# A fused pre-norm transformer layer on eight cores: output projection weights loaded after attention instead of partly during its last head, and result stores issued from ScalarE instead of SyncE

## The chip, the cores and the metric

The kernel runs on all eight cores of one Trainium2 chip, each with its own part of the work and no exchange between them. The metric is device time in microseconds of the slowest core. A core has TensorE (PE in the profile: matrix products into the eight PSUM banks), VectorE (DVE), ScalarE (ACT), GpSimd (POOL) and SyncE (SP). POOL here only issues DMAs; SP too.

## What is computed

One layer: x plus causal attention of layernorm(x), and that plus a gated feed-forward network of its layernorm. Batch 4, sequence 2048, width 2048, 16 heads of 128, hidden width 8192.

```python
def _L0_attn_ref(x, wq, wk, wv, wo):
    q = split_heads(x @ wq.T)
    k = split_heads(x @ wk.T)
    v = split_heads(x @ wv.T)
    scores = jnp.einsum('bhqd,bhkd->bhqk', q, k) / jnp.sqrt(jnp.asarray(HEAD_DIM, dtype=x.dtype))
    scores = jnp.where(causal[None, None, :, :], scores, neg_inf)
    attn = jax.nn.softmax(scores, axis=-1)
    out = jnp.einsum('bhqk,bhkd->bhqd', attn, v)
    return out.transpose(0, 2, 1, 3).reshape(B, S, D_MODEL) @ wo.T

def _L0_ffn_ref(x, w_gate, w_up, w_down):
    gated = jax.nn.silu(x @ w_gate.T) * (x @ w_up.T)
    return gated @ w_down.T

x = x + _L0_attn_ref(_layernorm(x), wq, wk, wv, wo)
x = x + _L0_ffn_ref(_layernorm(x), w_gate, w_up, w_down)
```

## The kernel before

Each core has one batch entry and half of its query rows: eight row tiles of 128 ("slots"), 1024 rows in all. It computes keys and values for all 2048 rows of its entry, so pairs of cores repeat that part. Inputs and weights lie in HBM as float32. A weight load issued from POOL casts them to bfloat16 on the way into SBUF; x, the intermediate x2 and the result are moved as float32 by plain DMAs.

The program runs in phases:

1. Layer norm of x, transposes of it, and the query projection of all heads.
2. For each of 16 heads: key and value projections (L394, L414), scores, exponentials (L459), transposed and scaled probabilities (L513, evicted at L522 and L526), the product with the values (L535), and the cast of the head's result into o_fm (L547).
3. Output projection (emit_wo_slot, L632). For each slot, 16 weight tiles woT[of] of 128x2048, four products of 512 columns each, accumulated over the 16 tiles in four banks. All 16 tiles are loaded once and stay for the eight slots. The epilogue (emit_wo_epilogue) adds x (tile xot) on VectorE into x2t (L644), stores x2t to the HBM scratch x2s (L651), and normalises it: a reduction on VectorE (L252), Square, Ln and Exp on ACT (L256, L259, L262), scaling on VectorE (L266). The normalised rows are transposed on TensorE one by one (emit_h2T, L613) and cast by ACT (L617), for two slots at a time, one round later. x2t, xot and h2tm have two buffers each.
4. Gate and up projections over 64 hidden tiles (L717, L728), silu on ACT (L739), product on VectorE (L746).
5. Down projection (L802) in four quarters of 512 output columns. A quarter takes 64 hidden tiles times eight row tiles, and fills all eight banks. At its end VectorE adds x2r, the residual read back from x2s (emit_x2r_dma, L778), into osb (L816), and osb is stored to the output (L821). x2r and osb have two buffers each, so the add of row tile tt + 2 waits for the load of its x2r, which waits for the add of tt, and for the store of osb of tt to land. TensorE's next quarter needs the banks one by one (dbank_free).

**What sets the order.** Nothing is scheduled: the code is written out in order, and each engine runs its own list strictly in that order. Class Plan keeps a count for each semaphore; Plan.do puts the waits ahead of the instruction on the same engine, so an instruction that waits holds up all behind it on that engine, DMA issues included. Plan.dma takes its semaphore in turn out of a group ("wld": four for weights, "ld": four for loads, "st": two for stores) and waits until the transfer before it on the same semaphore has landed. So at most four weight loads are in flight, and at most two stores. P.join() gives waits for everything issued so far; j_p2 is the one between attention and the output projection.

**The memory of woT.** woT lies at bytes 49792 to 115328 of each partition. Tiles 0 to 7 end at 82560 and overlie the second half of h1_fm, the normalised input of the key and value projections. Tiles 8 to 15 overlie q_all, which the scores of the last head still read. vbuf_free is the last product of the value projection of the last head. The loads of the first eight tiles wait for it, the ninth for j_p2:

```python
wo_dma_tok[of] = P.dma("gpsimd", lambda e, of=of: e.dma_start(
    out=sb["woT"][:, of, :], in_=dr["wo"][of, :, :]),
    [vbuf_free] if of < 8 else (j_p2 if of == 8 else []), "wld")
```

The first product of slot 0 waits for j_p2 too, and the first product of each tile for its load.

Of the kernel before, what the change touches and what calls it, by code (L numbers as in the profile page):

```python
# [178 lines left out]
def build_nc(phases=5):  # L179
# [21 lines left out]
    with es:  # L201
        for name, (off, shape, dt) in SB.items():
            sb[name] = nc.alloc_sbuf_tensor_at(name, shape, dt, offset=off)
        psA = es.enter_context(nc.psum_tensor("psA", [128, 1024], F32))
        psB = es.enter_context(nc.psum_tensor("psB", [128, 1024], F32))
        psC = es.enter_context(nc.psum_tensor("psC", [128, 512], F32))
        psD = es.enter_context(nc.psum_tensor("psD", [128, 512], F32))
        psE = es.enter_context(nc.psum_tensor("psE", [128, 512], F32))
        psF = es.enter_context(nc.psum_tensor("psF", [128, 512], F32))
        sbank = {"A0": (psA, 0), "A1": (psA, 512), "B0": (psB, 0),  # L210
                 "B1": (psB, 512), "C": (psC, 0), "D": (psD, 0),
                 "E": (psE, 0), "F": (psF, 0)}

        for nm, owner in (("pe", "tensor"), ("dve", "vector"), ("act", "scalar")):
            P.add_sem(nm, es.enter_context(nc.semaphore(nm)), owner)
        for g, n in DMA_GROUPS.items():
            owner = "gpsimd" if g == "wld" else "sync"
            for i in range(n):
                nm = "%s%d" % (g, i)
                P.add_sem(nm, es.enter_context(nc.semaphore(nm)), owner)  # L220

        emit_program(nc, P, sb, sbank, dr, phases)

        with nc.Block() as block:
            for eng in ENGINES:
                fns = P.ops[eng]
                getattr(block, eng)(lambda e, fns=fns: [f(e) for f in fns])
# [3 lines left out]
def emit_program(nc, P, sb, sbank, dr, phases=5):  # L231
# [3 lines left out]
    def bk(name, lo=0, hi=512):  # L235
        t, base = sbank[name]
        return t[:, base + lo: base + hi]
# [9 lines left out]
    def emit_ln(xt_ap, dst_ap, par, pre_waits, trash_ap):  # L247
        neg = stats[:, C_NEG + par: C_NEG + par + 1]
        aux = stats[:, C_AUX + par: C_AUX + par + 1]
        aux2 = stats[:, C_AUX2 + par: C_AUX2 + par + 1]  # L250
        inv = stats[:, C_INV + par: C_INV + par + 1]
        t_red = P.do("vector", lambda e: e.tensor_reduce(aux, xt_ap, AXX, AOP.add),  # L252
                     waits=pre_waits, inc="dve")
        t_nm = P.do("vector", lambda e: e.tensor_scalar(neg, aux, -1.0 / D, None, AOP.mult),
                    waits=[t_red], inc="dve")
        t_sq = P.do("scalar", lambda e: e.activation(trash_ap, xt_ap, AF.Square,  # L256
                                                     bias=neg, scale=1.0, accum_out=aux),
                    waits=[t_nm, t_eps], inc="act")
        t_ln = P.do("scalar", lambda e: e.activation(aux2, aux, AF.Ln,  # L259
                                                     bias=stats[:, C_EPS:C_EPS + 1], scale=1.0 / D),  # L260
                    waits=[t_sq], inc="act")
        t_inv = P.do("scalar", lambda e: e.activation(inv, aux2, AF.Exp, scale=-0.5),  # L262
                     waits=[t_ln], inc="act")
        toks = []
        for q in range(4):
            toks.append(P.do("vector", lambda e, q=q: e.tensor_scalar(  # L266
                dst_ap[:, q * 512:(q + 1) * 512], xt_ap[:, q * 512:(q + 1) * 512],
                neg, inv, AOP.add, AOP.mult),
                waits=[t_inv, t_nm], inc="dve"))
        return toks  # L270
# [31 lines left out]
    for qt in range(NQ):  # L302
        par = qt % 4
# [38 lines left out]
    for i in range(NKT):  # L342
        par = i % 4
# [23 lines left out]
    vbuf_free = None  # L367
# [220 lines left out]
    j_p2 = P.join()  # L588
# [4 lines left out]
    for of in range(NH):  # L593
        wo_dma_tok[of] = P.dma("gpsimd", lambda e, of=of: e.dma_start(
            out=sb["woT"][:, of, :], in_=dr["wo"][of, :, :]),
            [vbuf_free] if of < 8 else (j_p2 if of == 8 else []), "wld")

    xot = [sb["xot0"], sb["xot1"]]
    x2t = [sb["x2t0"], sb["x2t1"]]
# [7 lines left out]
    x2st_tok = [None] * NQ  # L607
# [31 lines left out]
    def emit_wo_epilogue(slot, banks):  # L639
        par = slot % 2  # L640
        ev_toks = []
        for q in range(4):
            bank = banks[q]
            t_ev = P.do("vector", lambda e, q=q, par=par, bank=bank: e.tensor_add(  # L644
                x2t[par][:, q * 512:(q + 1) * 512], bk(bank),
                xot[par][:, q * 512:(q + 1) * 512]),
                waits=[t_wo_mm[slot], xot_free[par]] + x2t_free[par], inc="dve")
            wo_bank_free[bank] = t_ev
            ev_toks.append(t_ev)
        xot_free[par] = ev_toks[-1]  # L650
        x2st_tok[slot] = P.dma("sync", lambda e, slot=slot, par=par: e.dma_start(  # L651
            out=dr["x2s"][slot * 128:(slot + 1) * 128, :], in_=x2t[par][:, :]),
            ev_toks, "st")
        t_norm = emit_ln(x2t[par][:, :], h2tm[par][:, :], par,
                         ev_toks + [h2T_done[par]], sb["trash3"][:, :])
        x2t_free[par] = t_norm + [x2st_tok[slot]]
        h2tm_free[par] = t_norm
        pend_T.append((slot, par))

    t_wo_mm = {}  # L660
    for r in range(4):
        slots = (2 * r, 2 * r + 1)
        for slot in slots:
            par = slot % 2
# [42 lines left out]
    for hc in range(64):  # L707
        par = hc % 2
# [61 lines left out]
    def emit_wd_dma(qtr, pair):  # L770
        par = pair % 4
        wd_dma[(qtr, pair)] = P.dma("gpsimd", lambda e, qtr=qtr, pair=pair, par=par: e.dma_start(
            out=wd[par][:, :, :], in_=dr["wd"][qtr, pair, :, :, :]),
            [wd_free[par]], "wld")

    def emit_x2r_dma(qtr, tt):
        par = tt % 2
        x2r_dma[(qtr, tt)] = P.dma("sync", lambda e, qtr=qtr, tt=tt, par=par: e.dma_start(  # L778
            out=x2r[par][:, :], in_=dr["x2s"][tt * 128:(tt + 1) * 128,
                                              qtr * 512:(qtr + 1) * 512]),  # L780
            [x2r_free[par], x2st_tok[tt]], "ld")
# [5 lines left out]
    for qtr in range(4):  # L787
        for hc in range(64):
            par = (hc // 2) % 4
            t_mm = None  # L790
            for tt in range(8):
                bank = wo_banks[tt]
                w = []
                if tt == 0:
                    w.append(wd_dma[(qtr, hc // 2)])
                    if qtr == 0:
                        w.append(hid_tok[hc])
                        if hc == 0:
                            w.extend(j_p4)
                if hc == 0:  # L800
                    w.append(dbank_free[bank])
                t_mm = P.do("tensor", lambda e, qtr=qtr, hc=hc, tt=tt, par=par, bank=bank: e.matmul(  # L802
                    bk(bank), sb["hidden"][:, hc, tt * 128:(tt + 1) * 128],
                    wd[par][:, hc % 2, :], start=(hc == 0), stop=(hc == 63)), waits=w,
                    inc="pe" if tt == 7 else None)
            if hc % 2 == 1:
                wd_free[par] = t_mm
                pair = hc // 2
                nxt = (qtr, pair + 4) if pair + 4 < 32 else (qtr + 1, pair + 4 - 32)
                if nxt[0] < 4:  # L810
                    emit_wd_dma(*nxt)
        t_mm_all = P.tok("pe")
        for tt in range(8):
            bank = wo_banks[tt]
            par = tt % 2
            t_ev = P.do("vector", lambda e, tt=tt, par=par, bank=bank: e.tensor_add(  # L816
                osb[par][:, :], bk(bank), x2r[par][:, :]),
                waits=[t_mm_all, x2r_dma[(qtr, tt)], osb_free[par]], inc="dve")
            dbank_free[bank] = t_ev
            x2r_free[par] = t_ev  # L820
            t_st = P.dma("sync", lambda e, qtr=qtr, tt=tt, par=par: e.dma_start(  # L821
                out=dr["out"][tt * 128:(tt + 1) * 128, qtr * 512:(qtr + 1) * 512],
                in_=osb[par][:, :]), [t_ev], "st")
            osb_free[par] = t_st
            nq = (qtr, tt + 2) if tt + 2 < 8 else (qtr + 1, tt + 2 - 8)
            if nq[0] < 4:
                emit_x2r_dma(*nq)
# [80 lines left out]
```

How the kernel before makes its waits and increments, by code:

```python
    def wait(self, eng, tok):  # L139
        sem, v = tok
        if v <= 0:
            return
        if self.waited[eng].get(sem, -1) >= v:
            return
        h = self.sems[sem]
        self.ops[eng].append(lambda e, h=h, v=v: e.wait_ge(h, v))
        self.waited[eng][sem] = v
# [1 line left out]
    def do(self, eng, build, waits=(), inc=None, k=1):  # L149
        for t in _flat(waits):
            self.wait(eng, t)
        if inc is not None:
            self.cnt[inc] += k
            h = self.sems[inc]
            self.ops[eng].append(lambda e, b=build, h=h, kk=k: b(e).then_inc(h, kk))
            return (inc, self.cnt[inc])
        self.ops[eng].append(lambda e, b=build: b(e))
        return None
```

## Time and profile before

| | us |
|---|---|
| median of the runs before (2) | 2879.48 (2876.94 to 2882.01) |
| profiled execution, its own time | 2882.66 |
| its span on the slowest core (core 5) | 2880.7 |
| spans of the eight cores | 2859.4 to 2880.7 |
| mean granted TensorE clock of the cores | 0.950 to 0.957 of full |
| TensorE busy (share of the span) | 2441.7 (85%) |
| VectorE, ACT, POOL busy | 557.9, 552.9, 169.2 |
| output projection, first product (L632) to last | 1244.0 to 1418.5 |
| down projection, adds of the first and of the last quarter begin | 2445.5 and 2856.0 |

A busy share is a mean over phases with different limits, so the stages are read one by one: in instructions in order of time, or in stretches with the busy time of each engine. In a row of the trace, the part in brackets is the time the engine was idle just before, and what ended it. An arrow points from what is read to what is written: woT<-wo_t is the load of woT from HBM. SPq, POOLq and ACTq are an engine's issues of DMAs; the time in such a row is the issue alone, not the transfer. All times count from the span's start, on core 5 where no other is named.

### The profile page before, as it was taken

Reading aid. Unit: us, or ns where it says so; the run is one execution under the profiler, and the core shown is the slowest. Engines: PE = TensorE matmul, PEld = TensorE weight load, DVE = VectorE, ACT = ScalarE, POOL = GpSimd, SP = SyncE. Lnnn points to the kernel's source line nnn. Section 1 sums busy time; section 2 is a strip of 40 time slices with the busy share of each in tenths; the row PEclk is TensorE's granted clock in tenths of the full one; section 3 lists DMA queues with packets and bytes.
Section 4 is the critical chain, followed back from the end, with each engine's and each line's share of the span. In section 5 each row is a group of like instructions: output and inputs, shape, how many; then the busy total and the mean of one; then the engine's idle time right before and its main releaser. Section 6 shows DMA issues by size and latency. Waiting matters only on the chain.

```text
span 2880.7 us, 31995 instructions; the slowest of 8 cores (2859.4 to 2880.7 us)
## 1 busy us (share of the span) xinstructions
PE 2441.7 (85%) x12352; PEld 1142.8 (40%) x12352; DVE 557.9 (19%) x978; ACT 552.9 (19%) x1090; POOL 169.2 (6%) x324
## 2 busy tenths in 40 slices
PE   2667788878888888878799999999999999787896
PEld 1233344444444444433344444444444444333332
DVE  4322233333333333323200010001000000000000
ACT  4433223242323232313300000000000000000000
POOL 0000000000000000000000000000000011111110
PEclk9988999999999999978899999999999999898998
DMA  5433211110110111263254444444444445555554
GB/s 176 113 103 80 44 17 21 17 21 15 23 22 16 18 20 23 42 120 117 81 88 79 75 76 78 74 80 74 79 75 76 78 63 74 109 85 95 94 93 92
DMA packets 61491, 196.36 MB, mean 68 GB/s; under 512 B 6944, under 2 KB 6944, under 8 KB 56096
## 3 DMA queue, kind: packets, MB, share of 16 engines
q0 software_dynamic: 46080, 134.24, 29.1%
q1 hardware_dynamic: 15264, 60.07, 6.6%
q8 instruction: 103, 1.69, 0.2%
q14 instruction: 44, 0.36, 0.0%
HBM read 311.72 MB, written 16.78 MB: 114 GB/s over the span
## 4 chain that ended last, share of the span: by engine, by line
PE 80%; ACT 7%; DMA 4%; DVE 4%; issue 4%; SPq 0%; DVEq 0%; ACTq 0%; POOL 0%; POOLq 0%
PE psA L717 8%; PE psB L728 8%; PE psA L394 4%; PE psA L414 4%; PE psA L802 4%; PE psB L802 4%; PE psB L394 4%; PE psF L728 4%; PE psB L414 4%; PE psD L717 4%; PE psC L717 4%; PE psE L728 4%; DMA x2r<-x2s 3%; PE psA L331 2%; ACT p_sb L459 2%
## 5 line engine op out<-in xcount | busy, mean ns | idle before, releaser
L459 ACT ACTIVATE p_sb<-psA,stats 128x1024 bf16<-128x1024 f32 (+3 forms) x128 | 132.6, 1036 | 560.9 <-PE psA L443 290.4
L717 PE MATMUL psA<-h_fm,wg 128*128 128x512 bf16 x1024 | 228.3, 381 | 8.0 <-issue 8.0
L728 PE MATMUL psB<-h_fm,wu 128*128 128x512 bf16 x1024 | 226.2, 379 | 0.0
L717 PE MATMUL psC<-h_fm,wg 128*128 128x512 bf16 x512 | 194.0, 379 | 0.0
L717 PE MATMUL psD<-h_fm,wg 128*128 128x512 bf16 x512 | 194.0, 379 | 0.0
L728 PE MATMUL psE<-h_fm,wu 128*128 128x512 bf16 x512 | 194.0, 379 | 0.0
L728 PE MATMUL psF<-h_fm,wu 128*128 128x512 bf16 x512 | 194.0, 379 | 0.0
L802 PE MATMUL psB<-wd,hidden 128*128 128x512 bf16 x512 | 155.8, 385 | 24.9 <-DVE osb L816 24.9
L802 PE MATMUL psA<-wd,hidden 128*128 128x512 bf16 x512 | 154.8, 383 | 5.6 <-DVE osb L816 3.8
L526 DVE CAST pt<-psD 128x512 bf16<-128x512 f32 x192 | 115.7, 603 | 210.3 <-PE psD L513 210.3
L717 PEld LDWEIGHTS psA<-h_fm,wg 128*128 128x128 bf16 x1024 | 100.6, 98 | 130.3 <-issue 11.0
L728 PEld LDWEIGHTS psB<-h_fm,wu 128*128 128x128 bf16 x1024 | 99.9, 98 | 121.1
L283 PE MATMUL psE<-eye,htm 128*128 128x128 bf16 x192 | 26.9, 290 | 137.7 <-DVE htm L266 130.5
L513 PE MATMUL psC<-diag,p_sb 128*128 128x128 bf16 x704 | 72.6, 221 | 75.0 <-ACT pt L522 72.7
L394 PE MATMUL psA<-h_fm,wkbuf 128*128 128x512 bf16 x512 | 123.8, 404 | 14.3 <-ACT p_sb L459 13.4
L746 DVE TENSOR_TENSOR hidden<-silu,psB 128x512 bf16<-128x512 bf16 x64 | 41.1, 684 | 422.1 <-PE psB L728 422.1
L414 PE MATMUL psA<-h_fm,wvbuf 128*128 128x512 bf16 x512 | 113.1, 379 | 6.3 <-ACT p_sb L459 6.3
L522 ACT CAST pt<-psC 128x512 bf16<-128x512 f32 x192 | 105.2, 548 | 63.2 <-PE psC L513 61.5
L394 PE MATMUL psB<-h_fm,wkbuf 128*128 128x512 bf16 x512 | 113.1, 379 | 0.0
L414 PE MATMUL psB<-h_fm,wvbuf 128*128 128x512 bf16 x512 | 113.1, 379 | 0.0
L802 PE MATMUL psC<-wd,hidden 128*128 128x512 bf16 x256 | 98.6, 385 | 15.4 <-DVE osb L816 15.4
L739 ACT ACTIVATE silu<-psA 128x512 bf16<-128x512 f32 x64 | 34.8, 596 | 394.8 <-PE psA L717 394.8
(124 smaller groups left out, 2976.2 us busy)
## 6 DMA issues: line engine op xcount, KB each, us to landing
wg<-wg_t POOLq DMA_DIRECT2D x64, 512.0 KB, 5.1
wu<-wu_t POOLq DMA_DIRECT2D x64, 512.0 KB, 5.1
wd<-wd_t POOLq DMA_DIRECT2D x128, 256.0 KB, 3.8
xt<-xkv SPq DMA_DIRECT2D x16, 1024.0 KB, 4.8
wqbuf<-wq_t POOLq DMA_DIRECT2D x16, 512.0 KB, 5.1
xt<-xq SPq DMA_DIRECT2D x8, 1024.0 KB, 9.5
wkbuf<-wk_t POOLq DMA_DIRECT2D x16, 512.0 KB, 5.1
wvbuf<-wv_t POOLq DMA_DIRECT2D x16, 512.0 KB, 5.1
```

Of the source, the lines that this page charges most:

```text
L331: t_mm = P.do("tensor", lambda e, h=h, sp=sp, c=c, bank=bank: e.matmul(bk(bank), sb["wqbuf"][:, c, :], sb["h1q"][:, c, sp * 512:(sp + 1) * ...
L394: t_mm = P.do("tensor", lambda e, h=h, sp=sp, c=c, bank=bank: e.matmul(bk(bank), sb["wkbuf"][:, c, :], sb["h1_fm"][:, c, sp * 512:(sp + 1) ...
L414: t_mm = P.do("tensor", lambda e, h=h, sp=sp, c=c, bank=bank: e.matmul(bk(bank), sb["wvbuf"][:, c, :], sb["h1_fm"][:, c, sp * 512:(sp + 1) ...
L459: t_exp = P.do("scalar", lambda e, s=s, slo=slo, shi=shi, sec=sec, sc_t=sc_t, sstat=sstat: e.activation(sb["p_sb"][:, P_OFF[s] + slo:P_OFF ...
L513: t_pt = P.do("tensor", lambda e, s=s, j=j, sl=sl, bank=bank: e.matmul(bk(bank, sl * 128, (sl + 1) * 128), sb["p_sb"][:, P_OFF[s] + j * 12 ...
L522: t_ev = P.do("scalar", lambda e, jpar=jpar, nv=nv, bank=bank: e.copy(pt[jpar][:, 0:nv * 128], bk(bank, 0, nv * 128)), waits=[t_pt, pt_fre ...
L526: t_ev = P.do("vector", lambda e, jpar=jpar, nv=nv, bank=bank: e.tensor_copy(pt[jpar][:, 0:nv * 128], bk(bank, 0, nv * 128)), waits=[t_pt, ...
L717: t_gmm = P.do("tensor", lambda e, hc=hc, c=c, half=half, par=par, gb=gb: e.matmul(bk(gb[half]), wg[par][:, c, :], sb["h2_fm"][:, c, half ...
L728: t_umm = P.do("tensor", lambda e, hc=hc, c=c, half=half, par=par, ub=ub: e.matmul(bk(ub[half]), wu[par][:, c, :], sb["h2_fm"][:, c, half ...
L739: t_silu[half] = P.do("scalar", lambda e, half=half, gb=gb: e.activation(sb["silu"][:, half * 512:(half + 1) * 512], bk(gb[half]), AF.Silu ...
L746: t_mul = P.do("vector", lambda e, hc=hc, half=half, ub=ub: e.tensor_tensor(sb["hidden"][:, hc, half * 512:(half + 1) * 512], sb["silu"][: ...
L802: t_mm = P.do("tensor", lambda e, qtr=qtr, hc=hc, tt=tt, par=par, bank=bank: e.matmul(bk(bank), sb["hidden"][:, hc, tt * 128:(tt + 1) * 12 ...
```

## The change

Three edits. The loads of all 16 woT tiles now stand behind j_p2 on POOL (the wait is on the first; POOL runs in order, so it holds for all). The stores of x2t to x2s are issued from ACT in place of SP. So are the stores of osb to the output.

```diff
     for of in range(NH):
         wo_dma_tok[of] = P.dma("gpsimd", lambda e, of=of: e.dma_start(
             out=sb["woT"][:, of, :], in_=dr["wo"][of, :, :]),
-            [vbuf_free] if of < 8 else (j_p2 if of == 8 else []), "wld")
+            j_p2 if of == 0 else [], "wld")
...
-        x2st_tok[slot] = P.dma("sync", lambda e, slot=slot, par=par: e.dma_start(
+        x2st_tok[slot] = P.dma("scalar", lambda e, slot=slot, par=par: e.dma_start(
             out=dr["x2s"][slot * 128:(slot + 1) * 128, :], in_=x2t[par][:, :]),
             ev_toks, "st")
...
-            t_st = P.dma("sync", lambda e, qtr=qtr, tt=tt, par=par: e.dma_start(
+            t_st = P.dma("scalar", lambda e, qtr=qtr, tt=tt, par=par: e.dma_start(
                 out=dr["out"][tt * 128:(tt + 1) * 128, qtr * 512:(qtr + 1) * 512],
                 in_=osb[par][:, :]), [t_ev], "st")
```

The order of instructions on POOL, around the step from the last value weights (wvbuf) to the loads of woT, with the semaphores each waits for:

```order
 L383 DMA wvbuf_73<-wv_t 128x2048 [waits pe,wld3]
-L594 DMA woT_75<-wo_t 128x2048 [waits pe,wld0]
+L594 DMA woT_75<-wo_t 128x2048 [waits pe,dve,act,ld0,ld1,ld2,ld3,wld0,wld1,wld2,wld3]
+L594 DMA woT_75<-wo_t 128x2048 x3
+L594 DMA woT_75<-wo_t 128x2048 [waits wld0]
 L594 DMA woT_75<-wo_t 128x2048 [waits wld1]
```

The wait for everything (the long list) moved from the ninth load to the first. The number of loads is the same.

On SP, at a quarter end of the down projection: x2r0 and x2r1 are the two buffers of the residual, osb0 and osb1 those of the result. Before:

```order
-L778 DMA x2r0_93<-x2s 128x512 [waits ld2]
-L778 DMA x2r1_94<-x2s 128x512 [waits ld3]
-L821 DMA out<-osb0_95 128x512 [waits dve,st0]
-L778 DMA x2r0_93<-x2s 128x512 [waits ld0]
-L821 DMA out<-osb1_96 128x512 [waits dve,st1]
-L778 DMA x2r1_94<-x2s 128x512 [waits ld1]
```

In the changed kernel these stores are gone from SP, where the loads of x2r follow each other, each with its own wait for the add that frees its buffer; they stand on ACT, behind its last silu:

```order
 L739 ACTIVATE silu_88<-psC 128x512 [waits pe,dve]
 L739 ACTIVATE silu_88<-psD 128x512 [waits dve]
+L821 DMA out<-osb0_95 128x512 [waits dve,st0]
+L821 DMA out<-osb1_96 128x512 [waits dve,st1]
```

On ACT, in the output projection, from the second round on: h2_fm takes the transposed rows, x2t0 and x2t1 are the sums of an even and an odd slot.

```order
 L617 CAST h2_fm_74<-psD 128x128 [waits pe]
+L651 DMA x2s<-x2t0_78 128x2048 [waits dve,st0]
 L256 ACTIVATE trash3_82,stats_44<-x2t0_78,stats_44 128x2048 [waits dve]
 L259 ACTIVATE stats_44<-stats_44 128x1 [waits act]
 L262 ACTIVATE stats_44<-stats_44 128x1 [waits act]
+L651 DMA x2s<-x2t1_79 128x2048 [waits dve,st1]
 L256 ACTIVATE trash3_82,stats_44<-x2t1_79,stats_44 128x2048 [waits dve]
```

The store of a slot now stands between the casts of the round before and the Square of its own layer norm; on SP the xot loads (L665) no longer have these stores between them.

## Rows read from the trace of the kernel before

**Rows 1.** The page: shares of the chain that ended last.

```profile
PE 80%; ACT 7%; DMA 4%; DVE 4%; issue 4%; SPq 0%; DVEq 0%; ACTq 0%; POOL 0%; POOLq 0%
```

**Rows 2.** POOL in order of time: start us, us, instruction, count, idle before.

```profile
1204.93 2.12 POOL L594 DMA_DIRECT2D woT<-wo_t  x4 [57.79 <-PE psF L283]
...
1213.16 0.53 POOL L594 DMA_DIRECT2D woT<-wo_t  x1 [2.22 <-DMA woT<-wo_t]
1217.08 0.53 POOL L594 DMA_DIRECT2D woT<-wo_t  x1 [3.39 <-DMA woT<-wo_t]
1220.73 0.53 POOL L594 DMA_DIRECT2D woT<-wo_t  x1 [3.12 <-DMA woT<-wo_t]
1244.39 2.11 POOL L594 DMA_DIRECT2D woT<-wo_t  x4 [23.13 <-DVE o_fm L547]
```

**Rows 3.** TensorE in order of time, slot 0 of the output projection.

```profile
1244.05 0.59 PE L632 MATMUL psA<-woT,o_fm 128*128 128x512 bf16 x2 [1.37 <-DVE o_fm L547]
...
1257.44 1.01 PE L632 MATMUL psA<-woT,o_fm 128*128 128x512 bf16 x2 [6.32 <-DMA woT<-wo_t]
...
1278.65 1.01 PE L632 MATMUL psA<-woT,o_fm 128*128 128x512 bf16 x2 [0.58 <-DMA woT<-wo_t]
...
1280.26 0.38 PE L632 MATMUL psC<-woT,o_fm 128*128 128x512 bf16 x1
```

**Rows 4.** Stretches: length, PE, PEld, DVE, ACT, POOL busy, clock, DMA share, GB/s.

```profile
1244.00:1257.00 13.00, 7.07 (x32) 3.06 (x32) 0.00 (x0) 0.00 (x0) 2.11 (x4) 0.97 0.91 218
1257.00:1280.40 23.40, 14.80 (x33) 3.72 (x34) 0.00 (x0) 0.00 (x0) 2.11 (x4) 0.50 0.91 148
2446.00:2475.00 29.00, 9.69 (x22) 2.85 (x23) 4.92 (x8) 0.00 (x0) 0.97 (x2) 0.59 0.60 154
2722.00:2752.00 30.00, 10.29 (x32) 3.46 (x33) 5.44 (x8) 0.00 (x0) 1.06 (x2) 0.66 0.60 157
```

**Rows 5.** Who waited for the x2r tile: us, times.

```profile
  DVE osb L816: 75.7, 23
```

**Rows 6.** SP, then VectorE, at the third quarter end, in order of time.

```profile
2722.92 0.34 SPq L821 DMA_DIRECT2D out<-osb  x1
2723.35 0.38 SPq L778 DMA_DIRECT2D x2r<-x2s  x1
...
2722.09 1.29 DVE L816 TENSOR_TENSOR osb<-psA,x2r 128x512 f32<-128x512 f32 x2 [111.59 <-PE psF L802]
2730.22 0.69 DVE L816 TENSOR_TENSOR osb<-psB,x2r 128x512 f32<-128x512 f32 x1 [6.84 <-DMA x2r<-x2s]
```

**Rows 7.** The x2r tile (issue ns, landing us), then the osb tile (landing).

```profile
L778 SPq DMA_DIRECT2D x2r<-x2s x32: 319/375/1232, 1422.5 to 2871.4; - x32
...
DMA to landing us min/median/max: 3.3/5.3/8.5
...
DMA to landing us min/median/max: 2.2/4.5/8.3
```

**Rows 8.** Epilogues of slots 1, 2 and 4 in order of time, several engines.

```profile
1297.00 2.29 DVE L252 TENSOR_REDUCE stats<-x2t 128x1 f32<-128x2048 f32 x1
...
1308.30 1.29 DVE L644 TENSOR_TENSOR x2t<-psA,xot 128x512 f32<-128x512 f32 x2 [3.78 <-PE psD L613]
...
1310.91 0.33 SPq L651 DMA_DIRECT2D x2s<-x2t  x1
...
1319.89 2.01 ACT L256 ACTIVATE trash<-x2t,stats 128x2048 bf16<-128x2048 f32 x1
...
1350.24 1.29 DVE L644 TENSOR_TENSOR x2t<-psA,xot 128x512 f32<-128x512 f32 x2 [3.71 <-PE psD L613]
```

**Rows 9.** POOL on core 6 in order of time.

```profile
1247.43 0.53 POOL L594 DMA_DIRECT2D woT<-wo_t  x1 [7.84 <-DMA woT<-wo_t]
1249.84 0.53 POOL L594 DMA_DIRECT2D woT<-wo_t  x1 [1.88 <-DMA woT<-wo_t]
...
1255.72 0.53 POOL L594 DMA_DIRECT2D woT<-wo_t  x1 [2.80 <-DMA woT<-wo_t]
```

## The prediction

> **What bounds the kernel now.** I read first the page's chain of work that ended last. TensorE holds 80% of it and DMA 4% [rows 1]: wherever the chip waits for a transfer, the time counts in full only if TensorE stands still too. The change touches three places, and I read each in its own view.
>
> First the start of the output projection. The instructions in order of time on POOL show four weight loads issued at 1204.93, four more singly until 1220.73, then nothing until 1244.39, when attention is over, and then the last eight [rows 2]. TensorE starts the projection at 1244.05, eats the eight tiles already there in 7 us, and waits at 1257.44 for the ninth (6.32 us idle); the sixteenth is used from 1278.65 and slot 1 begins at 1280.26 [rows 3]. From 1257 on this is a stretch bound by loads: the DMA share is 0.91 and the granted clock 0.50, the lower of the two levels (1.2 GHz) [rows 4], and yet a tile's four matmuls need only 1280.26 - 1278.65 = 1.6 us.
>
> Second the end of a quarter of the down projection. By the waits around the x2r tile, VectorE stood 75.7 us for x2r loads in 23 waits [rows 5]. The stretches around the first and the third quarter end show what TensorE loses: it is busy for 9.69 of 29 us and 10.29 of 30 us [rows 4], so it idles some 20 us at each of the three inner ends. The fourth is the tail of the kernel. One quarter end in order of time shows the pattern: two adds at once, the next two 8.1 us after the first, since each needs an x2r load that SP issues only after the out store [rows 6]. A quarter end holds eight adds, so three such rounds; four quarter ends make 12 rounds.
>
> Third the layer norm epilogues in the projection, where ACT and VectorE lie beside TensorE [rows 8].
>
> **The change part by part.** The time is built on the profiled execution: 2882.66 us, with a span of 2880.7. The median of the runs is 2879.48, so 3.2 us less; I take that off at the end.
>
> *woT loads behind the join.* Removed: the eight loads issued from 1204.93 to 1220.73, which TensorE did not wait for. Added: all sixteen start at about 1244.4. Nothing else is queued on POOL behind them but the next phase's wg loads, which wait for a later join. At most four are in flight, before and after, and the first four meet the same two 1 MB xot loads as today. So the first tile lands where the ninth lands now: used at 1257.44, 13 us after the issue. The further ones follow at today's pace: (1278.65 - 1257.44) / 7 = 3.03 us each [rows 3]. The sixteenth comes at 1257.44 + 15 x 3.03 = 1302.9, against 1278.65. **Cost: 8 x 3.03 = 24.2 us.** All of it is on the path, because TensorE's 1.6 us per tile hides in each gap already now, and every later slot and phase follows slot 0 in TensorE's order. Bounds: core 6, whose loads are up to 10 us ahead of core 5's, goes at (1255.72 - 1247.43) / 3 = 2.76 us, and its shortest gap is 2.41 [rows 9]: 8 x 2.41 = 19.3. The longest gap between issues on core 5 is 3.92 us (1213.16 to 1217.08) [rows 2]; if all fifteen gaps were that long, slot 0 would end 24.2 + 15 x 0.89 = 37.6 us late. I take 24.2, from the same core and the same kind of stretch. Gain from the loads gone in head 15: zero, since nothing there but POOL waited for one of them [rows 2].
>
> *x2s stores on ACT.* Eight issues leave SP and enter ACT, each ahead of the Square of L256. SP's issue takes 0.33 us [rows 8]; ACT's own price for one is in no row. From below it is nothing, from above the 1.232 us of the longest issue on SP [rows 7]. In odd slots the store is ready when the adds are, and the Square must wait for the reduction of 2.29 us anyway: hidden. In even slots ACT is still casting the transposes and starts the Square at 1319.89, long after the adds; the Square moves by 0.3 to 1.3 us, and what it feeds is read by the transposes of the next round, which stand beside the adds at 1350.24, 30 us after the start of the Square [rows 8]. So zero. Without that cover it would be 4 x 0.4 = 1.6 us. SP now passes the xot load of an even slot past the odd slot's store and issues it one slot's products sooner; the adds of slot 2 start at 1308.30, and the view names TensorE and not xot as what ended their wait, so that brings nothing either. x2t is freed by the store's landing, which in even slots comes some 9 us later (issued at 1320 in place of 1310.91 [rows 8]), with 25 us left to the adds at 1350.24.
>
> *out stores on ACT.* ACT has no instruction at the quarter ends (0.00 busy, x0 [rows 4]) and none after the last silu, so no work is queued behind the 32 new issues. On SP the x2r load goes out as soon as the add is done, and not 0.43 us later (2722.92 to 2723.35) [rows 6]. That is the sure part of one round. The store leaves when it did before, and the add of the next round needs it landed too (osb has two buffers): that is the floor. Median landing is 4.5 us for a store and 5.3 us for a load [rows 7]; the load thus ends 0.43 + 5.3 - 4.5 = 1.2 us after the store, and no more than that can be won by making the load early before the store takes over. In between lies what the load gains by not queueing behind 256 KB of store data; the bytes stay the same, so the store will land later if the load lands sooner. I take 0.6 us a round, near the issue. **Gain: 12 x 0.6 = 7.2 us**, bounds 0 (the loads land no sooner, since the shared DMA engines set the pace) and 14.6 (12 x 1.22).
>
> The Trainium skill ("DMA: Bandwidth & Descriptors", Issuing engines are not separate DMA queues) says that starting DMAs from several engines saves only the sequencer's time to issue them. By that rule the gain would be 12 x 0.43 = 5.2 us, and the time 2898.5. No row of this kernel has stores on ACT, so the trace can't confirm it yet.
>
> **Sum.** 24.2 - 7.2 = 17.0 us; 2882.7 + 17.0 = 2899.7 for an execution like the profiled one, 2896.5 as a median. Bounds: 19.3 - 14.6 = 4.7 to 37.6 - 0 = 37.6.
>
> **The rivals.**
> (a) *The store takes over.* The quarter ends stay as long as they are: the load's earlier start is lost in sharing the engines, or the osb store lands last. For it: the DMA share is 0.60 at the quarter ends [rows 4], and stores sometimes take 8.3 us [rows 7]. Against it: every one of the 23 waits was put down to x2r. Then +24.2: 2903.7.
> (b) *Faster.* A load that doesn't stand behind a store lands as fast as the fastest now, 3.3 instead of 5.3 us, and the stores too land well under their median. A round wins 0.43 + 2.0 = 2.4 us, 12 rounds 29.2 us, net -5.0: 2874.5. It decides when a round wins more than 24.2 / 12 = 2.0 us. For it: the spread of landings, 3.3 to 8.5. Against it: the store floor above, and a first round where wd loads are in flight as well.
> (c) *Slower.* All eight cores load sixteen tiles in one stretch, eight of them new in this stretch, and the pace halves: a gap of 6.06 us adds 15 x 3.03 = 45.5 to the sum, +62.5, 2942. It leaves the band of 2% (57.6 us, about what a measurement of this kernel can tell from no change) once the gap passes 3.03 + (57.6 - 17.0) / 15 = 5.7 us. Against it: in the profiled run the eight cores already load side by side, and the gaps in rows 2, 3 and 9 lie between 2.4 and 3.9 us.
>
> **How the numbers follow.** My forecast 0.62, (a) 0.20, (b) 0.12, (c) 0.06, half of it past 2%. The time is that of the forecast, 2896.5. The range runs from 2881, which takes in most of the lower bound of the costs (2884.2) and leaves out (b), to 2912, which takes in (a) and, with a part of the gain, gaps up to some 3.8 us. Within 2% holds nearly all: same 0.95, slower 0.03, faster 0.02 (it would take 50 us more than (b) gives).
>
> **What would show it.** Right: on POOL no woT load before the last o_fm cast, the first used some 13 us after it, fifteen gaps of about 3.0 us, slot 1 of the projection about 24 us later measured from TensorE's first L632. The rounds at the quarter ends shorter by 0.4 to 1.2 us, TensorE's idle time at an inner quarter end down from some 20 us to 18, VectorE's waits partly on the out stores. Even-slot Squares a little later, with no effect on TensorE. Wrong: gaps far from 3.0 us; rounds as long as before or over 2 us shorter; a wait of TensorE in the projection for ACT or VectorE that was not there; an ACT issue that takes longer than 1.3 us.

## The result and the profile after

The changed kernel takes 1.0068 times the time of the kernel before, with a 95% interval of 1.0056 to 1.0081: 19.6 us more. Its profiled execution took 2899.72 us with a span of 2897.4, against 2882.66 and 2880.7 before. (The median over all its runs, 2960.36 us, also holds runs in which the cores of one die had a lower clock; all comparisons here leave such runs out, and the profile of e2_stores_only, which is one, is not used.)

The page's chain, as in [rows 1]: TensorE 79%, DMA up by one point.

```profile
PE 79%; ACT 7%; DMA 5%; issue 4%; DVE 4%; ACTq 0%; DVEq 0%; POOL 0%; SPq 0%; POOLq 0%
```

**The start of the projection.** POOL in order of time on core 5, answering to [rows 2]. Attention ends some 4 us sooner in this execution, so distances are compared and not clock times.

```profile
1240.77 2.11 POOL L594 DMA_DIRECT2D woT<-wo_t  x4 [95.98 <-issue]
1253.57 0.53 POOL L594 DMA_DIRECT2D woT<-wo_t  x1 [10.69 <-DMA woT<-wo_t]
...
1287.99 0.53 POOL L594 DMA_DIRECT2D woT<-wo_t  x1 [2.33 <-DMA woT<-wo_t]
```

TensorE in the same stretch, answering to [rows 3]: the first tile, the last, the start of slot 1, and where slot 1 runs at the full clock again.

```profile
1253.81 1.01 PE L632 MATMUL psA<-woT,o_fm 128*128 128x512 bf16 x2 [14.93 <-DMA woT<-wo_t]
...
1299.78 1.01 PE L632 MATMUL psA<-woT,o_fm 128*128 128x512 bf16 x2 [1.29 <-DMA woT<-wo_t]
1301.44 0.63 PE L632 MATMUL psC<-woT,o_fm 128*128 128x512 bf16 x1
...
1304.85 0.38 PE L632 MATMUL psC<-woT,o_fm 128*128 128x512 bf16 x1
```

The first tile is used 13.0 us after its issue, the other fifteen follow at (1299.78 - 1253.81) / 15 = 3.06 us. There is no longer a burst of eight tiles at full pace at the front. Stretches, with the columns of [rows 4]: TensorE idle and then on the lower clock, the DMA engines nearly always busy; the third is the third quarter end. (The GB/s column counts a woT tile by the 0.5 MB of bfloat16 written, half of what is read.)

```profile
1240.50:1253.50 13.00, 0.00 (x0) 0.00 (x0) 0.00 (x0) 0.00 (x0) 2.11 (x4) 0.50 0.97 229
1253.50:1301.00 47.50, 29.19 (x63) 6.96 (x64) 0.00 (x0) 0.00 (x0) 6.35 (x12) 0.50 0.96 158
2739.00:2768.00 29.00, 9.48 (x28) 2.91 (x27) 5.44 (x8) 0.00 (x0) 1.05 (x2) 0.65 0.62 155
```

**The quarter ends.** What VectorE waited for before the adds into osb, answering to [rows 5], and then the landings of x2r and of osb, answering to [rows 7]:

```profile
  DMA out<-osb: 71.7, 23
  DMA x2r<-x2s: 0.6, 1
...
DMA to landing us min/median/max: 4.6/5.7/10.6
...
DMA to landing us min/median/max: 2.2/5.8/9.3
```

The 23 waits have changed their name: the store lands last now. Counted from the issue, on core 5, its median landing went from 4.5 to 5.8 us, that of the load from 5.3 to 5.7. The third quarter end in order of time, SP, ACT and VectorE, answering to [rows 6]:

```profile
2740.66 22.43 SPq L778 DMA_DIRECT2D x2r<-x2s  x8
...
2740.68 22.47 ACTq L821 DMA_DIRECT2D out<-osb  x8
...
2739.85 1.29 DVE L816 TENSOR_TENSOR osb<-psA,x2r 128x512 f32<-128x512 f32 x2 [111.64 <-PE psF L802]
2747.56 0.69 DVE L816 TENSOR_TENSOR osb<-psB,x2r 128x512 f32<-128x512 f32 x1 [6.42 <-DMA out<-osb]
```

Load and store leave 0.02 us apart, not 0.43; the next round's add comes 7.7 us after the first (8.1 before).

**ACT in the projection.** The store of slot 2 and its Square, right behind the casts, answering to [rows 8]:

```profile
1342.84 0.33 ACTq L651 DMA_DIRECT2D x2s<-x2t  x1
1343.27 2.00 ACT L256 ACTIVATE trash<-x2t,stats 128x2048 bf16<-128x2048 f32 x1 [0.45 <-issue]
```

**Two numbers for all cores.** One core of one execution is a thin basis for a few microseconds, so I worked out two distances on each of the eight cores of each profiled execution. "Slot 0" runs from the end of the last L535 product to the first product of slot 1. "Quarter end" runs from the start of the first add of a quarter to the end of the eighth. Means over the cores:

| | slot 0 | four quarter ends, sum | ratio to before, 95% interval |
|---|---|---|---|
| before | 36.9 | 22.6 + 24.2 + 21.6 + 20.7 = 89.2 | |
| after | 61.9 | 22.0 + 21.9 + 20.8 + 18.8 = 83.4 | 1.0068 (1.0056 to 1.0081) |
| e1_wo_only | 61.3 | 87.5 | 1.0087 (1.0044 to 1.0131) |
| e2_stores_only | | | 0.9962 (0.9932 to 0.9993) |
| e3_out_store_only | 36.4 | 83.0 | 0.9961 (0.9929 to 0.9992) |
| e4_load_first | 36.5 | 82.5 | 0.9972 (0.9944 to 1.0000) |
| e5_osb_deep | 61.1 | 78.4 | 1.0079 (1.0061 to 1.0097) |
| e6_x2r_deep | 61.4 | 22.2 + 21.6 + 20.8 + 11.2 = 75.8 | 1.0043 (1.0025 to 1.0061) |
| e7_both_deep | 61.2 | 4 x 4.9 = 19.5 | 0.9868 (0.9851 to 0.9884) |
| e8_xot_late | 56.0 | 81.6 | 1.0055 (1.0034 to 1.0076) |
| e9_before_deep | 37.3 | 19.5 | 0.9737 (0.9685 to 0.9788) |
| e10_before_deep_act | 37.0 | 19.5 | 0.9775 (0.9735 to 0.9814) |
| e11_six_in_flight | 61.2 | 79.4 | none |
| e12_deep_xot_late | 31.2 | 19.5 | 0.9734 (0.9689 to 0.9780) |

The change: +25.0 at slot 0, -5.8 at the quarter ends, in sum +19.2 us; measured 19.6. The second term is rough. Two kernels have the same quarter ends as the kernel before, with the stores on SP, and stand at 89.2 and 87.5 (before, e1_wo_only). Four have those of the changed kernel, with the out stores on ACT, and stand at 83.4, 83.0, 81.6 and 79.4 (after, e3_out_store_only, e8_xot_late, e11_six_in_flight, the last with more weight loads in flight). The two groups are apart, so the gain is there; its size is known to some 2 us at best.

How the gain comes about, from the landing times on all eight cores (24 adds of each, means): the x2r load landed 5.97 us after the end of the add that freed its buffer in the kernel before, and 5.23 us in the changed one; the out store of that add 4.87 and 5.46; the later of the two 5.97 and 5.47. The load came 0.74 us sooner, more than the 0.43 us of the issue; the store came 0.59 us later and overtook it; 0.50 us a round was left. TensorE's idle time in the 28 us from the first add of an inner quarter end went from 19.2 to 18.0 us (mean of three ends on eight cores).

### The profile page after: what moved, and what is told of

It reads as the page before. It is cut to its first block, busy times and chain, and to the rows that moved or that the text cites. A ratio compares the mean times of both kernels' runs of the same rounds, so it can differ in the third digit from the quotient of the medians.

```text
span 2897.4 us, 32038 instructions; the slowest of 8 cores (2883.7 to 2897.4 us)
## 1 busy us (share of the span) xinstructions
PE 2444.1 (84%) x12352; PEld 1140.9 (39%) x12352; DVE 558.1 (19%) x978; ACT 551.6 (19%) x1090; POOL 169.2 (6%) x324
## 4 chain that ended last, share of the span: by engine, by line
PE 79%; ACT 7%; DMA 5%; issue 4%; DVE 4%; ACTq 0%; DVEq 0%; POOL 0%; SPq 0%; POOLq 0%
PE psA L717 8%; PE psB L728 8%; PE psA L394 4%; PE psA L414 4%; PE psA L802 4%; PE psB L394 4%; PE psB L414 4%; PE psF L728 4%; PE psE L728 4%; PE psC L717 4%; PE psD L717 4%; PE psB L802 4%; DMA out<-osb 2%; PE psB L331 2%; ACT p_sb L459 2%
## 5 line engine op out<-in xcount | busy, mean ns | idle before, releaser
L717 PE MATMUL psA<-h_fm,wg 128*128 128x512 bf16 x1024 | 227.9, 381 | 8.7 <-DMA wg<-wg_t 8.7
L717 PE MATMUL psC<-h_fm,wg 128*128 128x512 bf16 x512 | 194.0, 379 | 0.0
L717 PE MATMUL psD<-h_fm,wg 128*128 128x512 bf16 x512 | 194.0, 379 | 0.0
L717 PEld LDWEIGHTS psA<-h_fm,wg 128*128 128x128 bf16 x1024 | 100.6, 98 | 130.6 <-issue 11.1
L394 PE MATMUL psA<-h_fm,wkbuf 128*128 128x512 bf16 x512 | 122.1, 400 | 14.2 <-ACT p_sb L459 13.4
L802 PE MATMUL psE<-wd,hidden 128*128 128x512 bf16 x256 | 97.9, 382 | 14.3 <-DVE osb L816 14.3
```

The lines of the kernel that those rows point to most:

```text
L394: t_mm = P.do("tensor", lambda e, h=h, sp=sp, c=c, bank=bank: e.matmul(bk(bank), sb["wkbuf"][:, c, :], sb["h1_fm"][:, c, sp * 512:(sp + 1) ...
L717: t_gmm = P.do("tensor", lambda e, hc=hc, c=c, half=half, par=par, gb=gb: e.matmul(bk(gb[half]), wg[par][:, c, :], sb["h2_fm"][:, c, half ...
```

## The experiments

**Taking the change apart.** Four kernels, each made from the kernel before.

e1_wo_only has the woT edit alone:

```diff
-            [vbuf_free] if of < 8 else (j_p2 if of == 8 else []), "wld")
+            j_p2 if of == 0 else [], "wld")
```

> Only the woT edit; both kinds of stores stay on SP. My theory (loads behind the join cost 8 gaps, stores win a little at the quarter ends): +24 to +26 us against the kernel before, ratio 1.0085, slot 1 of the projection 24 us later, quarter ends as before with VectorE waiting for x2r. Rival (the stores on ACT win nothing, and the late loads cost only what the changed kernel shows): +19.5 us, ratio 1.0068.

1.0087, which is +25 us, as my theory had it; the interval also holds the rival's 1.0068. The profile is clearer: slot 0 takes 24.4 us longer, not 19.5, and VectorE still waits for the loads:

```profile
  DMA x2r<-x2s: 72.5, 24
```

e2_stores_only has the two store edits and the woT loads as before:

```diff
-        x2st_tok[slot] = P.dma("sync", lambda e, slot=slot, par=par: e.dma_start(
+        x2st_tok[slot] = P.dma("scalar", lambda e, slot=slot, par=par: e.dma_start(
...
-            t_st = P.dma("sync", lambda e, qtr=qtr, tt=tt, par=par: e.dma_start(
+            t_st = P.dma("scalar", lambda e, qtr=qtr, tt=tt, par=par: e.dma_start(
```

> Both stores on ACT, woT loads as before. My theory: -5 to -8 us, ratio 0.9975, all of it at the four quarter ends; VectorE's wait there is put down to the out stores. Rival (the store takes over at once, nothing is won): 1.000.

0.9962, some 11 us with 9 either way: the stores on ACT do save time; "nothing is won" falls, though closely. That all of it lies at the quarter ends, and that the waits are for the stores, is read from e3_out_store_only.

e3_out_store_only has the second of these two edits alone.

> Only the out stores on ACT; x2s stores stay on SP. My theory (moving the x2s stores is hidden): the same as e2_stores_only within 1 us, ratio 0.9975. Rival (the store ahead of the Square on ACT, or the earlier xot loads, matter): the two differ by 2 us or more in the projection stage.

0.9961, as good as e2_stores_only. Moving the x2s stores is worth nothing that these runs can tell (the intervals are 0.3%, or 9 us, either way, so the "within 1 us" is not tested), and the saving is that of the out stores.

e4_load_first leaves every DMA on SP and swaps two steps at a quarter end:

```diff
+            nq = (qtr, tt + 2) if tt + 2 < 8 else (qtr + 1, tt + 2 - 8)
+            if nq[0] < 4:
+                emit_x2r_dma(*nq)
             t_st = P.dma("sync", lambda e, qtr=qtr, tt=tt, par=par: e.dma_start(
...
             osb_free[par] = t_st
-            nq = (qtr, tt + 2) if tt + 2 < 8 else (qtr + 1, tt + 2 - 8)
-            if nq[0] < 4:
-                emit_x2r_dma(*nq)
```

> Kernel before with one order swapped on SP: at a quarter end the x2r load is issued ahead of the out store of the same row tile, both still on SP. Theory 'order' (the load only has to leave 0.43 us sooner and stand ahead of the store's data): the wait moves to the out store, and the time is -3 to -8 us, like e3_out_store_only. Theory 'second ring' (the gain needs the stores on ACT's own ring): -2 us or less, since now the store stands behind the load's 256 KB and leaves 0.43 us later.

0.9972 and 82.5 us at the quarter ends, not to be told from e3_out_store_only (83.0). The ratio's interval (0.9944 to 1.0000) still holds "second ring"; it falls by the profile: what counts is that the load is not issued behind the store, on whichever queue. And the wait passes to the store here too:

```profile
  DMA out<-osb: 58.6, 24
```

**What sets the length of a round.** Three kernels, each made from the changed kernel. e5_osb_deep gives osb eight buffers and the stores eight semaphores:

```diff
-DMA_GROUPS = {"ld": 4, "wld": 4, "st": 2}
+DMA_GROUPS = {"ld": 4, "wld": 4, "st": 8}
...
-                waits=[t_mm_all, x2r_dma[(qtr, tt)], osb_free[par]], inc="dve")
+                waits=[t_mm_all, x2r_dma[(qtr, tt)], osb_free[tt]], inc="dve")
```

> The changed kernel with eight osb buffers and eight store semaphores, so that no add waits for a store to land. Theory 'equal floors' (since the change the load and the store of a row tile leave together and land together, 5.7 and 5.8 us; taking one wait away leaves the other): VectorE's 23 waits go back to x2r loads, the quarter ends shrink by 0 to 6 us in all, ratio to the kernel before 1.005 to 1.0068. Rival 'the store alone binds': the loads, being on their own ring, land 2 us sooner, -20 us or more, ratio 1.000 or less.

1.0079, above the 1.0068 that I had put as the upper end, and the same as after within the intervals. The waits go back to the loads:

```profile
  DMA x2r<-x2s: 59.8, 24
```

The quarter ends are 5.0 us shorter by the profile (78.4), which the time doesn't show, and e11_six_in_flight, whose buffers there are those of the changed kernel, stands at 79.4: so the 5.0 may be chance. The rest of the projection was 3 us longer in this execution (170.3 against 167.2, from slot 1's start to the first L717), and distances of that kind vary by 2 or 3 us between executions. The rival ("the store alone binds", -20 us) is gone.

e6_x2r_deep gives x2r eight buffers, in the memory of wg and wu, and loads them a quarter ahead:

```diff
-            nq = (qtr, tt + 2) if tt + 2 < 8 else (qtr + 1, tt + 2 - 8)
+            nq = (qtr + 1, tt)
             if nq[0] < 4:
                 emit_x2r_dma(*nq)
```

> The changed kernel with eight x2r buffers, loaded a quarter ahead, so that no add waits for a load; osb stays at two. Theory 'equal floors': the 23 waits stay on the out stores; these land somewhat sooner since fewer loads stand in the same moment, -3 to -12 us against the changed kernel, ratio 1.003 to 1.006. Rival 'the load binds and the store is only named': -40 us or more, ratio below 0.995.

1.0043, -7 us against the changed kernel. Where it comes from says more than its size: the three inner quarter ends are as long as before (22.2, 21.6, 20.8), the whole gain lies in the tail, 11.2 in place of 18.8. At an inner end each add still sends out a load, now for the next quarter; in the tail there is none to send. The waits are still for the stores, as expected. The tail on core 7:

```profile
2877.51 1.29 DVE L821 TENSOR_TENSOR osb<-psA,x2r 128x512 f32<-128x512 f32 x2 [111.81 <-PE psF L807]
2880.77 1.29 DVE L821 TENSOR_TENSOR osb<-psB,x2r 128x512 f32<-128x512 f32 x2 [1.97 <-DMA out<-osb]
2884.05 0.69 DVE L821 TENSOR_TENSOR osb<-psC,x2r 128x512 f32<-128x512 f32 x1 [1.99 <-DMA out<-osb]
```

A round with stores alone takes 3.3 us (2877.51 to 2880.77; 3.0 to 3.4 on all cores). With loads beside them, the inner rounds of this kernel take 3.9 to 9.0 us, 6.1 on the mean: at the third quarter end of the same core the pairs start 6.8, 5.3 and 6.1 us apart. An inner end also has weight loads and the next quarter's matmuls beside it, and the tail has not. But the tail of the changed kernel has neither, only the x2r loads, and its rounds take 5.3 us on the mean (4.5 to 6.7). So a store isn't slow of itself. It lands late because 256 KB of load share the moment, whether an add needs that load or not. That the need makes no difference is read from the inner ends, which are as long as before with the loads a quarter ahead.

e7_both_deep has both edits.

> The changed kernel with both: eight osb and eight x2r buffers. Theory: a quarter end needs only eight adds at 0.61 us, about 5 us in place of 21; three inner ends win 16 us each, the tail some 8 (its eight stores must still land): -55 us, ratio 0.988. Rival (VectorE or the banks bind before that): less than -30 us.

0.9868, as expected (0.988). The adds run back to back:

```profile
2470.10 1.29 DVE L827 TENSOR_TENSOR osb<-psA,x2r 128x512 f32<-128x512 f32 x2 [111.10 <-PE psF L813]
2471.31 1.28 DVE L827 TENSOR_TENSOR osb<-psB,x2r 128x512 f32<-128x512 f32 x2
2472.50 0.68 DVE L827 TENSOR_TENSOR osb<-psC,x2r 128x512 f32<-128x512 f32 x1
```

One wait taken away gave nothing or 7 us by the ratios, both together 58 (1.0068 to 0.9868).

**What bounds the woT loads.** e8_xot_late, from the changed kernel, puts the xot loads of slots 0 and 1 behind the last tile:

```diff
-                [xot_free[par]] + (j_p2 if r == 0 else []), "ld")
+                [xot_free[par]] + ([wo_dma_tok[NH - 1]] + j_p2 if r == 0 else []), "ld")
```

> The changed kernel, but the two xot loads of slots 0 and 1 wait until the last woT load has landed. Theory 'the start of the projection is bound by bytes' (18 loads share the DMA engines): the first tile is used some 6 us after its issue and not 13, the pace stays near 3.0 us, slot 0 ends 5 to 8 us sooner, and xot hides behind slot 1: ratio 1.004 to 1.005. Rival 'each load costs a fixed latency with four in flight': slot 0 ends where it does now, 1.0068 or worse.

Slot 0 takes 56.0 in place of 61.9 us. POOL's first issue and TensorE's first use lie 6.6 us apart in place of 12.9 (means of the eight cores), here on core 6, where it is 7.3:

```profile
1244.74 2.11 POOL L594 DMA_DIRECT2D woT<-wo_t  x4 [93.75 <-issue]
...
1252.04 1.01 PE L632 MATMUL psA<-woT,o_fm 128*128 128x512 bf16 x2 [9.19 <-DMA woT<-wo_t]
```

The time, 1.0055, is in the direction of the theory, a little above its 1.005, and its interval overlaps that of the changed kernel.

e11_six_in_flight, from the changed kernel:

```diff
-DMA_GROUPS = {"ld": 4, "wld": 4, "st": 2}
+DMA_GROUPS = {"ld": 4, "wld": 6, "st": 2}
```

> The changed kernel with six weight loads in flight in place of four, in all phases. Theory 'the start of the projection is bound by bytes': the woT tiles land at the same pace of 3.0 us, the first of them even later (it shares with five others), slot 0 ends within 2 us of the changed kernel: ratio 1.006 to 1.008. Rival 'fixed latency, four in flight': the pace becomes 2.0 us, slot 0 ends some 12 us sooner, ratio 1.003 or less.

No ratio came out: only two of its runs, 2906.81 and 2910.56 us, can be compared, and they lie inside the spread of the kernel before in that session (2885.53 to 2914.33). The profile has to settle the question alone. Core 6, first and last tile:

```profile
1259.87 3.17 POOL L594 DMA_DIRECT2D woT<-wo_t  x6 [95.29 <-issue]
...
1274.02 1.01 PE L632 MATMUL psA<-woT,o_fm 128*128 128x512 bf16 x2 [16.16 <-DMA woT<-wo_t]
...
1318.71 1.01 PE L632 MATMUL psA<-woT,o_fm 128*128 128x512 bf16 x2 [0.55 <-DMA woT<-wo_t]
```

The pace is (1318.71 - 1274.02) / 15 = 2.98 us, and slot 0 takes 60.1 to 62.8 us on the eight cores, against 60.1 to 63.7. The first tile comes 14.2 us after its issue on this core, but 12.1 on the mean of the eight against 12.9 in the changed kernel: it is not "even later", and that part of the expectation failed. A fixed latency with four in flight would have given a pace of 2.0 us. So the loads are bound by what they move together, a tile of 1.05 MB read in 2.98 to 3.06 us, which is 343 to 352 GB/s, with the DMA engines 0.96 busy; whether the HBM or the DMA engines set that rate, no run separates. The Trainium skill ("HBM Reference", Specifications (TRN2)) gives about 358 GB/s per core when both cores of a pair stream; the trace agrees within 5%. No run here had one core of a pair streaming alone.

**A better version.** Since the terms are separate, the woT loads of the kernel before and the deep buffers should add up. e9_before_deep is the kernel before with both buffer edits of e7_both_deep; its stores stay on SP.

> The kernel before (woT loads early, both stores on SP) with eight osb and eight x2r buffers. Theory: the late woT loads and the waits at the quarter ends are separate terms, so this saves the 19 to 25 us of the woT edit over e7_both_deep, and needs no store on ACT: ratio 0.978 to 0.981 against the kernel before, about -58 us. Rival 'the stores belong on ACT once nothing waits for them': 0.985 or more, with waits of VectorE left at the quarter ends.

e10_before_deep_act is the same with the out stores on ACT.

> As e9_before_deep, but with the out stores on ACT. Theory (with deep buffers no one waits for a store or a load, so the issuing engine is without effect): the same as e9_before_deep within 0.15%. Rival: the stores on ACT are worth the same 0.3 to 0.4% as with two buffers.

0.9737 and 0.9775, both with the expected quarter ends (19.5) and slot 0 (37). Two expectations were missed: e9_before_deep came out below its range of 0.978 to 0.981, and e10_before_deep_act is 0.38% above it, not within 0.15%. The intervals are half a per cent either way, because the kernel before varied in that session (2885 to 2914 us), so neither miss is resolved by the ratios. Against e7_both_deep the ratio is lower by 0.0131 and 0.0093, that is 38 and 27 us, where slot 0 explains 24; the surplus lies within the intervals. Both rivals fall all the same. For e9, no wait of VectorE is left at the quarter ends. For e10, the compared runs of e10_before_deep_act (2829.56 to 2842.14 us) all lie above those of e9_before_deep (2818.44 to 2829.30): with two buffers ACT was worth 0.39%, with deep buffers it wins nothing, and may cost a little. Why it should cost anything is open; the distances in the table are the same.

e12_deep_xot_late is e9_before_deep with the edit of e8_xot_late.

> e9_before_deep with the two xot loads of slots 0 and 1 behind the last woT load. Theory (the bytes of xot stand ahead of the eight late tiles as they stand ahead of sixteen in the changed kernel): slot 0 takes about 31 us after the end of attention in place of 37, and 4 to 6 us are saved over e9_before_deep, ratio 0.972 to 0.977 against the kernel before. Rival (the adds of slot 0 come so late that slot 2 waits for its banks, or the saving was by chance): no difference to e9_before_deep, and TensorE waits for an add.

Slot 0 takes 31.2 us, 6.1 less than in e9_before_deep, and no new wait of TensorE for an add appears. The ratio is 0.9734 (0.9689 to 0.9780), not to be told from 0.9737, so that the 6 us reach the time is not shown. It has the lowest time of the study, a median of 2805.20 us against 2883.37 for the kernel before in the same session, on another chip than e9_before_deep.

## Why the prediction was right

The prediction, 2896.5 us and no change by 2%, held: the ratio of 1.0068 makes 2899.1 of the median of 2879.48 that it started from, 2895.6 to 2902.8 by the interval, which leaves rival (a)'s 2903.7 just outside. The profiled execution took 2899.72 against the 2899.7 forecast for it, which is luck: the two terms were off by 0.8 and 1.4 us the same way, and executions differ by more than that. Its steps:

- **woT loads, 24.2 us.** 25.0 by the profiles, 24.4 with this edit alone. The first tile came after 13.0 us, as put, and the gap was 3.06 us in place of 3.03. The reason given (a pace set by loads, with matmuls hidden in the gaps) stands; that this pace is one of bytes and not of latencies, which the prediction assumed when it carried today's gap over, was tested by e8_xot_late and e11_six_in_flight. What I left out: slot 1 starts on the lower clock and keeps it until 1304.85, eight products at 0.43 us in place of 0.22, 1.7 us on core 5. Over all cores the rest of the projection is the same (167.1 and 167.2).
- **x2s stores on ACT, zero.** Nothing speaks against it: e2_stores_only and e3_out_store_only differ by 0.01%, with 0.3% either way, and the rest of the projection is as long as before. The issue on ACT takes 0.33 to 0.36 us, inside the bounds. The Square of an even slot comes 0.45 us later, with no effect on TensorE.
- **out stores on ACT, 7.2 us.** 5.8 us by the profiles, 0.48 us a round in place of the 0.6 taken. The sign and the bounds held. By the Trainium skill's rule ("DMA: Bandwidth & Descriptors", Issuing engines are not separate DMA queues) only the issue time of 0.43 us a round is saved, 5.2 us in all. The measured 5.8 is nearer to that, but distances that vary by 2 us can't tell 5.2 from 7.2. The way to the sum was as forecast and not that of the rule: on the mean of the eight cores the load landed 0.74 us sooner after the add, more than the issue. Core 5 alone shows less (6.60 and 6.27 us after the add), since both landings from the issue grew there.
- **The floor.** I had put it 1.2 us below, from the medians of the landings, while noting that the store lands later if the load lands sooner. That second half is what cut the gain: the store came 0.59 us later and was the last in 23 of 24 waits on core 5. So rival (a) was right on the name of the wait, and wrong that this would cancel the gain. TensorE's idle time fell from 19.2 to the 18.0 us that I had named, on the mean of all cores and inner ends. The third end of core 5, with 29 - 9.48 = 19.5 us against 30 - 10.29 = 19.7, would have shown nothing. The second end of core 5 won, and the tails won 1.9 us on the mean.
- **Rivals (b) and (c).** Single rounds won more than 2.0 us (six of 96, one of them on core 5, 8.6 to 6.1), others lost; by the sums in the table the mean is 0.48. No gap came near 5.7 us; the longest on any core was 4.47 (1273.42 less 1268.95 on POOL, core 5).

## What to carry to other kernels

A load that can begin under the phase before is worth its full transfer time at the pace of the loads it would join, here 3.0 us per 1 MB tile: count it in bytes, not in latencies, and look for other bytes (xot) that can step back. When two transfers in parallel hold up one instruction, taking one away shows little or nothing (0 and 7 us) and both together show all (58 us); so give both deep buffers before judging either. Moving the store to another engine's queue won 0.5 us a round here, about the issue time, and putting the load ahead of it on the same queue won the same.

## What I had not expected

A prefetch of the next quarter disturbs as much as a load that is needed now: in e6_x2r_deep the inner rounds stayed at 6.1 us on the mean with no add waiting for a load, and fell to 3.3 us only where no load was issued. And the larger prize lay beside the change: the waits at the quarter ends cost some 70 us (89.2 less 19.5) in a kernel whose TensorE is busy for 85% of its span.
